# Three of the first loads of a transformer layer issued from ScalarE's queue

**Trace summary.** One profiled execution on the slowest core, in us unless ns is written; L12 is line 12 of the kernel. 1 busy time (PEld: TensorE's weight loads), 2 busy tenths in 40 slices (PEclk: granted clock), 3 DMA queues, 4 the chain that ended last, 5 costly groups with the idle time before them and its releaser, 6 DMA issues.

```text
span 148.6 us, 2370 instructions; the slowest of 8 cores (147.4 to 148.6 us)
## 1 busy us (share of the span) xinstructions
PE 140.9 (95%) x786; PEld 98.2 (66%) x786; DVE 109.6 (74%) x249; ACT 76.2 (51%) x114; POOL 70.2 (47%) x66
## 2 busy tenths in 40 slices
PE   4978999998999999999999999999999999999983
PEld 4954778767786658584578638569694385776342
DVE  1685889885994879996567868888944368999551
ACT  4034799999469722250368535615473029564030
POOL 2002506008998898506890069999899500000000
PEclk9999999999999999999999999999999999999999
DMA  4899603035203030000003000030000000000000
GB/s 57 218 308 304 232 4 71 0 79 148 62 0 71 0 71 2 4 0 0 0 0 69 6 0 2 0 71 4 0 0 0 4 0 0 0 18 0 0 4 18
DMA packets 3757, 6.79 MB, mean 46 GB/s; under 512 B 665, under 2 KB 1314, under 8 KB 3746
## 3 DMA queue, kind: packets, MB, share of 16 engines
q1 hardware_dynamic: 3746, 6.64, 17.0%
HBM read 3.85 MB, written 0.13 MB: 27 GB/s over the span
## 4 chain that ended last, share of the span: by engine, by line
PE 77%; DVE 15%; DMA 4%; issue 1%; ACT 1%; SPq 0%; DVEq 0%
PE od L951 20%; PE st L938 11%; PE st L939 11%; DVE part L730 8%; PE free L885 6%; DMA x_sb<-in_x 4%; PE od L885 3%; PE free L863 3%; PE free L915 3%; PE od L975 3%; PE free L960 3%; PE free L871 2%; DVE k_hl L716 2%; PE free L897 2%; PE od L863 1%
## 5 line engine op out<-in xcount | busy, mean ns | idle before, releaser
L492 POOL TENSOR_TENSOR acc<-acc,pT 128x1024 f32<-128x1024 f32 (+7 forms) x24 | 37.7, 1573 | 17.9 <-PE od L951 8.5
L730 DVE TENSOR_REDUCE part<-free 128x1 f32<-128x512 f32 (+1 forms) x49 | 29.6, 629 | 7.5 <-PE free L885 4.3
L587 ACT ACTIVATE pT<-st 128x1024 f32<-128x1024 f32 (+1 forms) x24 | 23.4, 989 | 22.8 <-PE st L939 22.8
L938 PE MATMUL st<-q_hh,k_hl 128*128 128x512 f32 (+4 forms) x96 | 33.8, 357 | 0.0
L939 PE MATMUL st<-q_lm,k_h 65*128 65x512 f32 (+4 forms) x96 | 30.3, 342 | 0.0
L951 PE MATMUL od<-pT,v_sb 128*64 128x512 f32 (+7 forms) x136 | 22.2, 459 | 0.0
L938 PEld LDWEIGHTS st<-q_hh,k_hl 128*128 128x128 f32 x96 | 18.2, 190 | 5.1 <-issue 2.5
L939 PEld LDWEIGHTS st<-q_lm,k_h 65*128 65x128 f32 x96 | 18.2, 189 | 2.5 <-issue 0.5
L885 PE MATMUL free<-k_hl,q_hh 128*128 128x512 f32 (+1 forms) x49 | 19.1, 413 | 0.7 <-issue 0.4
L730 DVE TENSOR_REDUCE part<-od 128x1 f32<-128x512 f32 (+1 forms) x24 | 15.6, 651 | 2.4 <-PE od L885 1.1
L951 PEld LDWEIGHTS od<-pT,v_sb 128*64 128x64 f32 x136 | 8.7, 137 | 12.7 <-issue 11.1
(11 more groups left out here) (163 smaller groups left out, 234.2 us busy)
## 6 DMA issues: line engine op xcount, KB each, us to landing
k_h<-k_hl SPq DMA_DIRECT2D x16, 128.0 KB, 2.3
x_sb<-in_x SPq DMA_DIRECT2D x4, 256.0 KB, 7.6
w_sb<-in_w1b SPq DMA_DIRECT2D x1, 580.5 KB, 8.5
w_sb<-in_w SPq DMA_DIRECT2D x1, 576.0 KB
wq_sb<-in_wq SPq DMA_DIRECT2D x2, 256.0 KB, 7.0
wo_sb<-in_wo SPq DMA_DIRECT2D x1, 512.0 KB, 9.7
q_hh<-q_hh SPq DMA_DIRECT2D x2, 256.0 KB, 3.6
wkvg_sb<-in_wkvg SPq DMA_DIRECT2D x1, 264.0 KB, 5.9
```

What stands on the lines that cost most here:

```text
L492: pool.tensor_tensor(total, total, probs(u)[:, :, at:at + w], ALU.add).then_inc(pool_added, 1)
L587: nc.scalar.activation(probs(u)[:, :, lo:], st[u % 2][:, :, lo:], ACT.Exp, scale=SCALE).then_inc(exp_ready, 1)
L730: nc.vector.reduce_max(dst, bank(e)[:, 0:w], AX.X).then_inc(pre_used, 1)
L938: mm(dst, k_hl[:, kv, keys], q_hh[:, kv, cols], start=True, stop=False)
```

**Old kernel.**

| what | value |
|---|---|
| median of 3 runs | 149.92 us (149.85 to 150.3) |
| the profiled execution's own time | 150.44 us |
| its span, slowest core (core 5) | 148.6 us |
| spans of cores 0 to 7 | 147.8, 148.3, 147.5, 147.5, 147.4, 148.6, 148.0, 147.9 us |
| first statistics (on `xo`) start, cores 0 to 7 | 3.5, 3.8, 3.1, 2.9, 3.0, 3.3, 3.5, 3.2 us |
| TensorE, VectorE, ScalarE, GpSimd busy on core 5 | 95%, 74%, 51%, 47% |
| DMA of core 5 in 2 to 3 us, 3 to 4 us, 4 to 5 us | 153, 37, 211 GB/s |

**Reference program.**

```python
x = hidden_states                      # (1, 2048, 128), float32
xn = layernorm(x)
q, k, v = xn @ Wq.T, xn @ Wk.T, xn @ Wv.T    # 16 heads of q, 4 of k and v, 64 wide
attn = softmax(causal(q @ k.T * 64**-0.5)) @ v @ Wo.T
shared = gelu(xn @ sw1 + sb1) @ sw2 + sb2
top2 of softmax(xn @ gate_w + gate_b) weigh 8 experts: gelu(xn @ w1[e] + b1[e]) @ w2[e] + b2[e]
out = x + attn + shared + routed
```

**Modification.** ScalarE issues the loads of chunk 0, of `wkvg` and of the masks as its first three instructions, ahead of its table load. SyncE issues the remaining loads in the order they had. `load_x` becomes a helper of both. Buffers, semaphores, the amounts loaded and the compute instructions stay.

```diff
+        def load_x(queue, c):
+            queue.dma_start(x_sb[:, NO + CH * c:NO + CH * c + CH, :],
+                            x[W * c:W * c + W, :].rearrange("(p t) d -> p t d", p=P)).then_inc(x_in[c + 1], 16)
+
         @block.sync
         def _(sp):
-            def load_x(c):
-                sp.dma_start(x_sb[:, NO + CH * c:NO + CH * c + CH, :],
-                             x[W * c:W * c + W, :].rearrange("(p t) d -> p t d", p=P)).then_inc(x_in[c + 1], 16)
-
             sp.dma_start(x_sb[:, 0:NO, :], xo.rearrange("(t p) d -> p t d", p=P)).then_inc(x_in[0], 16)
-            load_x(0)
             sp.dma_start(wq_sb[:, 0, :], wq[:, 0, :]).then_inc(wq_in[0], 16)
-            sp.dma_start(wkvg_sb[:, :], wkvg).then_inc(wkvg_in, 16)
-            load_x(1)
-            sp.dma_start(all_masks[:, :], masks).then_inc(masks_in, 16)
+            load_x(sp, 1)
             sp.dma_start(w1_sb[:, :, :], w1b1).then_inc(w1_in, 16)
-            load_x(2)
-            load_x(3)
+            load_x(sp, 2)
+            load_x(sp, 3)
...
+            load_x(act, 0)
+            act.dma_start(wkvg_sb[:, :], wkvg).then_inc(wkvg_in, 16)
+            act.dma_start(all_masks[:, :], masks).then_inc(masks_in, 16)
             nc.scalar.preload_act_table_set("sqrt_and_others")
             act.wait_ge(consts, 7)
```

**After the run.** New time over old: 1.0059, so slower.

The kernel with the change takes 150.83 us (median of 7 runs, 150.25 to 151.37) against 149.85 us (7 runs, 149.71 to 150.3) for the kernel before, a ratio of 1.0059 with a 95% interval of 1.0037 to 1.0081. It is slower by about 0.9 us. One of the 25 executions of the kernel before that were timed beside the experiments took 152.44 us, with one core 2.3 us longer than the others and at a lower clock; that slow state is left out of all comparisons.

The account below looks back on a forecast made before the run. The slowest of eight cores, its chain beginning with chunk 0, was taken as the bound: 149.92 us, less 0.3 for an earlier chunk 0, plus 0.3 for contention, gives 149.9 us, range 149.2 to 150.7.

Parts of the forecast that it names:

- a gain of 0.3 us from an earlier chunk 0: Slowest core's start: the key projection could come 0.73 us earlier, of which only about 0.3 us moves the time.
- a loss of 0.3 us from a later landing of the core's own tokens: Start: chunk 0 (256 KB) moving beside the own tokens (128 KB) costs 0.3 us, at most 1.2 to 1.7.
- a gap that chunk 0 could fill: DMA traffic between 3 and 4 us: engines moved only 37 GB/s, so contention was estimated at 0.3 us.
- a shift at the first key projection: After the first 13 us: work is one fixed order, so such a shift should reach the end nearly whole.
- ScalarE's issues and its late table load: ScalarE's start: three issues of about 0.45 us each, table load ending near 3.4 us, before the first root at 4.3: free.
- The way in which it was said to end slower: Own tokens land 0.8 us later on all cores, core 1 ends near 149.1 us, time 150.5 us; slower: 0.30.

**Why the prediction was wrong.**

The prediction was 149.9 us with a range of 149.2 to 150.7, and 150.83 us was measured. It set against each other a gain of 0.3 us from an earlier chunk 0 and a loss of 0.3 us from a later landing of the core's own tokens. The kind of loss was right, its size was not, and the gain did not come.

The main cause: the own tokens (128 KB), which VectorE needs first, now share the DMA engines with large loads that ScalarE issues at the same moment on a second queue, and land 0.88 us later on the mean of the cores (first statistics at 4.20 us, before at 3.32 us). The key projection follows that landing at a fixed distance: ScalarE's first copy of a key tile starts 10.1 us after the first statistics on seven of eight cores. With the loads of `wkvg` and the masks alone issued by ScalarE at 0.73 us the own tokens land at 4.60 us and the kernel takes 151.41 us; with the very same two loads issued by ScalarE from 1.86 us on they land at 3.13 us and it takes 149.66 us.

- **The loss was named, and sized 0.3 us; it is 0.88 us.** This is the term of the sum that failed. The estimate reasoned that the engines moved only 37 GB/s between 3 and 4 us on one core, a gap that chunk 0 could fill. But that core's own tokens had landed at 3.31 us, and the engines moved 74 GB/s from 3.0 to 3.5 us and none from 3.5 to 4.0 us: the gap lay behind the transfer that had to be spared, and could not spare it. Chunk 0 filled it (196 to 361 GB/s on the eight cores with the change), and its bytes went ahead too. On core 1 chunk 0, with twice the bytes, landed 3.0 us after the issue and the own tokens 3.2 us after it. The Trainium skill, DMA: Bandwidth & Descriptors, section "Issuing engines are not separate DMA queues", says that loads started by different engines interleave on the same 16 DMA engines and that more issuers save only issue time. By that rule, the trace agrees: the two loads landed within 0.2 us of each other, and the second issuer brought no earlier landing of the first.
- **The gain of 0.3 us for an earlier chunk 0 did not come.** It rested on one traced execution, 150.44 us long, in which one core of eight waited 0.68 us for chunk 0 and ended at 148.6 us. Over 24 executions of the kernel before the median of the slowest span is 148.1 us, so the sum took off a wait that the median of 149.92 us hardly held. With the change nobody waits for chunk 0, but its statistics start at 6.55 to 7.64 us where they started at 5.85 to 6.90 us, since they follow those of the own tokens.
- **That a shift at the first key projection reaches the end nearly whole** is true of a core that meets the same waits afterwards. On the mean of the cores a shift of 0.85 us behind the projection became 0.03 us at the end, because a masking on VectorE near 59 us, held by GpSimd's instruction for about 1.0 us on all eight cores before, was free on six of eight. It hardly helps the time, which the slowest core sets. In the traced executions of the seven kernels other than the one before, the slowest core was one that still paid in five, and one that had lost clock in the other two. Over the executions taken the slowest span has a median of 148.9 us (7) against 148.1 us (24), 0.8 us more, close to the 0.88 us of the landing.
- **ScalarE's issues and its late table load were judged rightly as free.** Three loads of 64 bytes issued by ScalarE in its first microseconds, all others left where they were, gave 150.14 us, a ratio of 1.0011 (0.9987 to 1.0035).
- **A drop of TensorE's clock was not foreseen, and is a companion and not the cause.** On the slowest core of the traced execution with the change TensorE was busy 1.66 of the 4 us from 8 to 12 us, and its granted clock was 0.63 in the next 4 us; the key tile's copy came 2.30 us later than on this core before, of which 1.27 us are the landing and the remaining 1.0 us, worked out, this idling and the lower clock. But with 22 warm-up multiplications instead of 18 the slowest core kept a clock of at least 0.99 in nine of ten runs (in the tenth it was level with one at 0.986), and the time was 150.86 us. The four of the seven runs of the change whose slowest core kept its clock took 150.25 to 151.02 us.
- **The way in which it was said to end slower** was that all cores' own tokens land 0.8 us later, the slowest span is 149.1 us and the time 150.5 us. That is what happened, in kind and nearly in size. But the time lies 1.75 to 1.93 us above the slowest span in the runs of the change, so a span of 149.1 us means about 151.0 us: the 150.5 us put the median of 149.92 us together with the slowest span (148.6 us) of an execution that itself took 150.44 us.

The windows of the slowest core with the change, core 0 (us, busy of PE, PEld, DVE, ACT, POOL, clock, DMA share, GB/s):

```profile
8.00:12.00 4.00, 1.66 (x12) 0.84 (x11) 3.42 (x20) 1.07 (x3) 0.00 (x0) 0.95 1.01 311
12.00:16.00 4.00, 4.00 (x16) 1.78 (x16) 1.77 (x12) 1.35 (x4) 1.50 (x2) 0.63 0.98 335
```

Before, the same core was busy 3.53 us in the first of these stretches and its clock was 1.00 in both.

What stays open is how the two queues share the engines. Two things are seen with large loads issued at 0.73 us on the second queue: other bytes go ahead of the own tokens' landing (by an estimate 0.58 MB in all on core 0, 0.34 MB before), and the traffic starts more slowly (139 GB/s from 2.0 to 2.5 us on the mean of the cores, 238 GB/s before). What each contributes is not shown. And why GpSimd's pair of subtractions stood 0.3 to 0.5 us closer ahead of the masking on six cores was not traced to its start.

**What to carry to other kernels.**

When one small load gates the start, issue no large load beside it at the same moment: here a second queue did not bring a second path. A gap in the traffic is worth something only if it lies ahead of the landing that counts. Put on the second queue only loads that are wanted late, and issue them a little behind the first; here 1.1 us behind, well before the first had landed, turned a loss of 1% into a gain of 0.2%. A load that is wanted early does not belong among them: with chunk 0 issued late as well the kernel took 153.79 us. Where a kernel is as long as the slowest of several cores, ask what a change does to each core: here about 1.0 us was given back on six of eight cores, and the time rose all the same.

**What the runs showed of the hardware beyond that.**

- One masking of VectorE, 128x256 from SBUF, took 0.42 to 0.52 us or 1.29 to 1.53 us by whether GpSimd's instruction was near its end or had just begun, and with it whole cores fell in two groups: 132.9 to 133.4 us or 133.9 to 134.4 us from the first key copy to the end, in every kernel tried.
- In the kernel in which ScalarE issued all three loads later, a load of 256 KB issued 0.64 us later than before took 7.6 us instead of 5.66 us, on the slowest cores of the two.
- The same own tokens, issued at 0.73 us on every core, landed anywhere from 2.94 to 3.82 us before, and from 4.19 to 5.65 us with `wkvg` and the masks beside them. That the spread widens is not shown in general: it is 0.88 us before, 1.46 us there, and 0.78 us with chunk 0 beside them, in one traced execution each.
